# The last two of 32 attention heads in halves of the tokens, with the running sum of the output put into PSUM by TensorE

### What is the reference?

```python
# x: 1024 tokens x 512; 32 heads of 128; 8 experts, 2 for each token
h = layernorm(x)
q, k, v = silu(h @ qkv_w.T)            # 32 heads
for blk in blocks:                      # linear attention with decay, in order of tokens
    scores = (q_blk @ k_blk.T) * diag_decay
    attn_blk = scores @ v_blk + (q_blk * q_decay) @ kv
    kv = kv * block_decay + (k_blk * k_decay).T @ v_blk
xf = attn * rsqrt(mean(attn * attn) + eps)          # over all 32 heads
x2 = x + sigmoid(h @ gate_w.T) * (norm_w * xf) @ out_w.T
n = layernorm(x2)
top = top_k(n @ W_gate + b_gate, 2)
out = x2 + mean over top of relu(n @ W_e + b_e)
```

### Which lines change?

The loop ends one pair of phases earlier. Phase 30 is written out, and behind it heads 30 (`GA`) and 31 (`GB`) are attended first for tokens 0 to 511 and then for tokens 512 to 1023; head 31 is projected in the order q, k, gate of the first half, then of the second. The output of heads 28 and 29 (`old_tile`) goes on adding to `yacc` on VectorE; heads 30 and 31 (`new_tile`) add into a PSUM bank in which `base_tile` has put `yacc`, now for all eight tiles. The chunks use one set of buffers. The order of the loads of expert weights, of the routing of each pair of tiles, and the number of VectorE instructions in the root and in the routing change too.

```diff
-LAST = HEADS + 2
+LAST = HEADS + 1
+BY_HALF = [("q", 0), ("k", 0), ("g", 0), ("q", 1), ("k", 1), ("g", 1)]
-        ps_y = [ps_vo, ps_proj[0], ps_proj[1]]
+        ps_y = [ps_proj[0], ps_proj[1], ps_proj[0], ps_proj[1], ps_vo, ps_proj[0], ps_t, ps_kv]
@@ SP: loads of the expert weights, 1 MB for each half of an expert
-            for e in range(EXPERTS):
-                sp.dma_start(*whole(weh, 0, e)).then_inc(we_in[e], 16)
-            sp.wait_ge(s_done, TILES * HEADS)
...
-            for e in range(LATE):
-                sp.dma_start(*whole(wel, 1, e)).then_inc(we_in[e], 16)
-            for t in range(TILES):
-                sp.wait_ge(x2_ready, t + 1)
-                sp.dma_start(out[t * P:(t + 1) * P, :], xs[:, t, :]).then_inc(out_sent, 16)
-            sp.wait_ge(y_done, PAIRED + TILES)
-            for e in range(LATE, EXPERTS):
-                sp.dma_start(*whole(wel, 1, e)).then_inc(we_in[e], 16)
+            sp.wait_ge(proj_done, BANKS * HEADS)
+            sp.wait_ge(piece_sent, 32 * HEADS)
+            expert(2)
+            sp.wait_ge(y_done, PAIRED)
+            expert(0)
+            expert(1)
+            for t in range(G1):
+                store(t)
+            sp.wait_ge(o_done, 2 * HEADS)
+            sp.wait_ge(gt_ready, 2 * HEADS)
+            for e in range(3, LATE):
+                expert(e)
+            for t in range(G1, TILES):
+                store(t)
+            sp.wait_ge(y_last, TILES)
             sp.dma_start(be[:, :, :].rearrange("p e h -> p (e h)"),
...
             for n in range(AHEAD):
                 sp.dma_start(rows[n][:, :], slots_at[places[n]]).then_inc(rows_in[n], 16)
+            for e in range(LATE, EXPERTS):
+                expert(e)
@@ GpSimd
-            for t in range(G1, TILES):
-                pool.wait_ge(y_scaled, t - G1 + 1)
-                nc.gpsimd.tensor_tensor(xs[:, t, :], xs[:, t, :], yacc[:, t, 0:HID], ALU.add).then_inc(y_based, 1)
@@ VectorE: the root, and the choice of experts
-                link(nc.vector.tensor_tensor(tmp[:, cols], tmp[:, cols], var[:, cols], ALU.mult))
-                link(nc.vector.tensor_scalar(tmp[:, cols], tmp[:, cols], -0.5, 1.5, ALU.mult, ALU.add))
-                link(nc.vector.tensor_tensor(dst[:, cols], inv[:, cols], tmp[:, cols], ALU.mult))
+                link(nc.vector.scalar_tensor_tensor(tmp[:, cols], tmp[:, cols], -0.5 * times, var[:, cols],
+                                                    ALU.mult, ALU.mult))
+                return nc.vector.scalar_tensor_tensor(dst[:, cols], tmp[:, cols], 1.5 * times, inv[:, cols],
+                                                      ALU.add, ALU.mult)
-                link(nc.vector.tensor_tensor(more[:, :, :, :], other, own, ALU.is_gt))
-                link(nc.vector.tensor_tensor(same[:, :, :, :], other, own, ALU.is_equal))
-                link(nc.vector.tensor_tensor(same[:, :, :, :], same[:, :, :, :],
-                                             lower.unsqueeze(1).broadcast_to(grid), ALU.mult))
-                link(nc.vector.tensor_tensor(more[:, :, :, :], more[:, :, :, :], same[:, :, :, :], ALU.add))
+                link(nc.vector.tensor_tensor(more[:, :, :, :], other, own, ALU.subtract))
+                link(nc.vector.tensor_tensor(more[:, :, :, :], more[:, :, :, :],
+                                             lower.unsqueeze(1).broadcast_to(grid), ALU.is_ge))
@@ VectorE: the order of the second half
+            rms(0)
+            weighted(GA, 4)
+            x2(0)
+            state(GA, 4)
+            weighted(GA, 5)
+            x2(1)
+            group_var(0)
+            state(GA, 5)
+            add_old(6)
+            weighted(GA, 6)
             group_norm(0)
+            state(GA, 6)
+            weighted(GA, 7)
+            x2(2)
+            add_old(7)
+            last_gated(GA, 1)
+            last_gated_lo(GA, 1)
+            weighted(GB, 4)
+            x2(3)
+            state(GB, 4)
+            group_var(1)
+            weighted(GB, 5)
+            group_norm(1)
+            state(GB, 5)
+            weighted(GB, 6)
+            choose(0)
+            state(GB, 6)
+            weighted(GB, 7)
+            place(0)
+            last_gated(GB, 1)
+            last_gated_lo(GB, 1)
+            choose(1)
             rms(1)
+            x2(4)
+            place(1)
+            x2(5)
+            group_var(2)
+            x2(6)
             group_norm(2)
+            x2(7)
+            group_var(3)
             group_norm(3)
@@ TensorE
+            def base_tile(t):
...
+                nc.tensor.matmul(ps_y[t][:, :], ident[:, :], yacc[:, t, 0:HID], start=True, stop=False)
+            def new_tile(t):
...
+                pair_tile(ps_y[t], 0, t, False).then_inc(y_last, 1)
+            for s in range(G1):
+                scores(GA, s)
+                projected(3 * s, 3 * s + 3)
+                attended(GA, s)
+                old_tile(s)
+            for s in range(G1):
+                scores(GB, s)
+                projected(12 + 2 * s, 14 + 2 * s)
+                attended(GB, s)
+                if s == 0:
+                    old_tile(4)
+            projected(20, 24)
+            old_tile(5)
             base_tile(0)
+            rms(0)
+            new_tile(0)
+            scores(GA, 4)
             base_tile(1)
+            new_tile(1)
+            attended(GA, 4)
+            scores(GA, 5)
+            old_tile(6)
+            attended(GA, 5)
+            scores(GA, 6)
             base_tile(2)
+            new_tile(2)
+            attended(GA, 6)
+            scores(GA, 7)
+            old_tile(7)
+            attended(GA, 7)
             base_tile(3)
+            new_tile(3)
+            scores(GB, 4)
             turn_x2(0)
+            attended(GB, 4)
+            scores(GB, 5)
+            base_tile(4)
             turn_x2(1)
+            attended(GB, 5)
             logits(0)
             logits(1)
+            scores(GB, 6)
+            base_tile(5)
+            attended(GB, 6)
+            scores(GB, 7)
             turn_x2(2)
+            attended(GB, 7)
+            base_tile(6)
             place(0)
             place(1)
+            turn_x2(3)
+            base_tile(7)
             logits(2)
             logits(3)
+            rms(1)
+            new_tile(4)
+            new_tile(5)
             place(2)
             place(3)
+            new_tile(6)
+            new_tile(7)
```

More of the change, by code:

```diff
@@ L74, in flags @@
         g = self.base
-        return 1 <= g <= HEADS, g < HEADS, self.half == 1 and 3 <= g < HEADS, g >= 2
+        return g >= 1, True, self.half == 1 and g >= 3, g >= 2
 def need(eng, semaphore, value):
@@ L276, in layer, with chunk, chunk_kv, half @@
         GROUPS = TILES // G2
-        WLAST = LAST // 2
-        TAIL = (HEADS - 1) * TILES
-        PAIRED = (HEADS // 2 - 1) * TILES
+        GA, GB = HEADS - 2, HEADS - 1
+        OLD = (HEADS // 2 - 2) * TILES
+        PAIRED = OLD + TILES
+        SEQ = [(h, s) for k in range(2) for h in (GA, GB) for s in range(k * G1, (k + 1) * G1)]
+        SEQ_KV = [(h, s) for h, s in SEQ if s < KVN]
         PRE = 2
         LATE = 6
-        ps_y = [ps_vo, ps_proj[0], ps_proj[1]]
[L284 to L288, removed]
+        ps_y = [ps_proj[0], ps_proj[1], ps_proj[0], ps_proj[1], ps_vo, ps_proj[0], ps_t, ps_kv]
+        def chunk(h, s):
+            return TILES * GA + SEQ.index((h, s))
+        def chunk_kv(h, s):
+            return KVN * GA + SEQ_KV.index((h, s))
+        def half(h, k):
+            return 2 * GA + 2 * k + h - GA if h >= GA else 2 * h + k
+        def bank(what, th):
+            return BANKS * GB + BY_HALF.index((what, th)) + 1
         def loop(engine):
-            return nc.Fori(0, (HEADS - FIRST) // 2, engines=[engine], hint_back_edge=True)
+            return nc.Fori(0, (HEADS - FIRST) // 2 - 1, engines=[engine], hint_back_edge=True)
         @block.sync
@@ L320, in phase @@
                     sp.dma_start(piece[:, :], experts[g.times(1)]).then_inc(piece_in, 16)
-                    need(sp, w_lo[j], g.pair(HC, HC))
-                    sp.dma_start(raw[j][:, :, :], weights[g.times(1, 2)]).then_inc(raw_in[j], 16)
+                    if g.reg is not None or g.base < HEADS - 1:
+                        need(sp, w_lo[j], g.pair(HC, HC))
+                        sp.dma_start(raw[j][:, :, :], weights[g.times(1, 2)]).then_inc(raw_in[j], 16)
                     for k in range(2):
@@ L568, in phase @@
                         nc.scalar.activation(piece_hi[:, :], piece[:, :], ACT.Copy).then_inc(piece_hi_ready, 1)
[L569 to L572, removed]
+                    if s % 2 == 0:
                         if s == 0:
@@ L623, in turned @@
                     act.wait_ge(logit_done, t - 1)
-                nc.scalar.activation(xT[t % 2][:, :, :], ps_o[t % 2][:, :].rearrange("p (c i) -> p c i", i=P),
+                nc.scalar.activation(xT[t % 2][:, :, :], ps_o[t % 2 if t >= G1 else 0][:, :].rearrange("p (c i) -> p c i", i=P),
```

(188 more changed lines are left out.)

324 lines of the change are left out of this document (148 added, 176 removed).

### What does the profiler show before the change?

One profiled execution on the slowest core, in us unless ns is written; L12 is line 12 of the kernel. 1 busy time (PEld: TensorE's weight loads), 2 busy tenths in 40 slices (PEclk: granted clock), 3 DMA queues, 4 the chain that ended last, 5 costly groups with the idle time before them and its releaser, 6 DMA issues.

```text
span 1305.0 us, 22020 instructions
## 1 busy us (share of the span) xinstructions
PE 1245.7 (95%) x7324; PEld 1087.5 (83%) x7324; DVE 509.4 (39%) x1075; ACT 449.8 (34%) x922; POOL 292.3 (22%) x226
## 2 busy tenths in 40 slices
PE   5999999999999999999999999999999999983986
PEld 4898888889898988888888989898888888773765
DVE  6234334343434333433434343433343343475332
ACT  4333333333333333333333333333333333341222
POOL 3222112122122211211212212221121121224243
PEclk9999999999999999999999999999999999995898
DMA  8222221122222222222112222222222211498586
GB/s 284 85 86 85 86 79 59 60 73 85 85 85 85 85 69 84 85 85 77 59 58 76 85 85 85 85 85 68 85 85 85 77 60 58 145 387 317 121 152 102
DMA packets 53933, 132.98 MB, mean 102 GB/s; under 512 B 6608, under 2 KB 10832, under 8 KB 49424
## 3 DMA queue, kind: packets, MB, share of 16 engines
q1 hardware_dynamic: 49200, 122.09, 28.7%
q0 software_dynamic: 4704, 10.52, 4.5%
HBM read 84.44 MB, written 48.15 MB: 102 GB/s over the span
## 4 chain that ended last, share of the span: by engine, by line
PE 88%; DMA 4%; DVE 3%; issue 2%; ACT 1%; POOLq 1%; POOL 0%; SPq 0%; DVEq 0%; ACTq 0%
PE ps_proj L953 14%; PE ps_proj L955 14%; PE ps_proj L954 14%; PE ps_vo L955 9%; PE ps_vo L953 9%; PE ps_vo L954 9%; PE ps_o L1022 4%; PE ps_s L980 4%; PE ps_o L1027 4%; PE ps_kv L1017 4%; PE ps_t L978 2%; DMA out<-relu,rows 2%; DMA out<-sq,rows 1%; DMA xs<-x 1%; DVE stats L693 1%
## 5 line engine op out<-in xcount | busy, mean ns | idle before, releaser
L953 PE MATMUL ps_proj<-xl,wh 128*128 128x512 f32 x768 | 324.2, 422 | 1.9 <-DVE xl L710 1.9
L955 PE MATMUL ps_proj<-xh,wl 128*128 128x512 f32 x768 | 302.4, 394 | 0.0
L954 PE MATMUL ps_proj<-xh,wh 128*128 128x512 f32 x768 | 300.3, 391 | 0.0
L533 ACT ACTIVATE kn<-ps_t,cst 128x128 f32<-128x128 f32 x222 | 81.8, 368 | 450.8 <-PE ps_t L978 445.2
L752 DVE TENSOR_TENSOR pm<-ps_s,cst 128x128 f32<-128x128 f32 x254 | 74.0, 291 | 351.6 <-PE ps_s L980 351.3
L431 POOL TENSOR_TENSOR qdT<-qT,cst 128x512 f32<-128x512 f32 x64 | 97.7, 1526 | 396.2 <-ACT qT L565 209.1
L955 PEld LDWEIGHTS ps_proj<-xh,wl 128*128 128x128 f32 x768 | 144.5, 188 | 33.9
L953 PEld LDWEIGHTS ps_proj<-xl,wh 128*128 128x128 f32 x768 | 145.6, 190 | 24.0 <-DVE xl L710 2.8
L954 PEld LDWEIGHTS ps_proj<-xh,wh 128*128 128x128 f32 x768 | 145.8, 190 | 22.7
L419 POOL TENSOR_TENSOR sqacc<-sqacc,sq 128x512 f32<-128x512 f32 x64 | 82.7, 1293 | 363.9 <-ACT sq L517 363.9
L953 PE MATMUL ps_vo<-wl,xh 128*128 128x256 f32 x512 | 154.3, 301 | 0.0
(11 more groups left out here) (175 smaller groups left out, 1911.9 us busy)
## 6 DMA issues: line engine op xcount, KB each, us to landing
raw<-weights SPq DMA_DIRECT2D x34, 1280.0 KB, 7.0
slots_at<-blank SPq DMA_DIRECT2D x64, 258.0 KB, 7.2
piece<-experts SPq DMA_DIRECT2D x32, 256.0 KB, 2.8
pieces_hi<-piece_hi SPq DMA_DIRECT2D x32, 256.0 KB, 2.0
pieces_lo<-piece_lo SPq DMA_DIRECT2D x32, 256.0 KB, 2.0
weh<-pieces_hi SPq DMA_DIRECT2D x8, 1024.0 KB, 13.9
wel<-pieces_lo SPq DMA_DIRECT2D x8, 1024.0 KB, 13.3
rows<-slots_at SPq DMA_DIRECT2D x23, 258.0 KB, 3.6
```

The costliest lines, as they stand in the source:

```text
L533: nc.scalar.activation(kn[:, :], pst[:, 0:HD], ACT.Copy, scale=cst[prev][:, KD:KD + 1]).then_inc(kn_ready, 1)
L953: nc.tensor.matmul(ps, stat[0], mov[1], start=first, stop=False)
L954: nc.tensor.matmul(ps, stat[0], mov[0], start=False, stop=False)
L955: return nc.tensor.matmul(ps, stat[1], mov[0], start=False, stop=last)
```

### How fast was the old version?

| | before |
|---|---|
| median of 3 | 1309.5 us (1308.27 to 1309.97) |
| profiled execution | 1306.82 us, span 1305.0 us |
| TensorE, weight load | 1245.7 us (95%), 1087.5 us (83%) |
| VectorE, ScalarE, GpSimd | 509.4, 449.8, 292.3 us |
| chain that ended last | PE 88%, DMA 4%, VectorE 3%, issue 2%, ScalarE 1% |

### What happened to the run time?

Run time stayed within half a per cent, up by 0.26%.

| | before | after |
|---|---|---|
| median of 20 each | 1309.34 us (1306.78 to 1312.4) | 1312.69 us (1308.16 to 1317.29) |
| ratio, 95% interval | | 1.0026 [1.0017, 1.0034] |
| profiled execution | 1306.82 us, span 1305.0 | 1311.11 us, span 1309.3 |
| TensorE busy | 1245.7 us | 1253.4 us |
| VectorE, ScalarE, GpSimd busy | 509.4, 449.8, 292.3 us | 499.1, 445.1, 286.6 us |

The change costs 3.35 us, a quarter of a per cent, and the executions spread wider than before. VectorE has 10 us less to do and TensorE nearly 8 more. The records give every execution's granted TensorE clock as a mean over the span: of the 20 after, the two at 0.980 took 1308.16 and 1308.62 us, the four at 0.974 took 1313.88 to 1317.29 us.

What follows compares the result with a forecast made beforehand. TensorE bounds up to the last head, then VectorE: its 47 us become about 56, the plan comes near 1191 to 1195 instead of 1197, the wait shrinks 2 or 3. Some 5 to 6 us off: 1304 us, 1293 to 1314.

Steps and rivals of the forecast that it cites:

- Four more base tiles on TensorE: From the last head's projection on: almost no TensorE work removed, four base tiles added at 0.86 us each in the chain.
- The first part: From 1100 us, the last head's projection: about 34.5 us as before, ending with half of both heads' chunks still open.
- Then VectorE is again the chain: After the first part: VectorE's 47 us lose about 4, gain 7 to 12 for chunks and about 4 for additions, gating.
- The wait of 11.6 us shrinks by 2 or 3: From plan to gathered rows: 2 or 3 us less, with rows requested earlier and the 7.4 us scatter meeting less traffic.
- Rows ahead of the last 4 MB of weights save: Before the experts: rows are asked for ahead of the last 4 MB of weights, part of the 2 or 3 us.
- The stage of the experts stays: From the experts' start to the end: no change in time claimed.
- The strongest way to the other side: VectorE's fixed order makes eight late chunks cost about 4.5 us each, 36 in all, end near 1314 us; slower 0.21.

### Why was the prediction wrong?

Forecast were 5 to 6 us less (1304 us, 1293 to 1314, 60% for faster); measured were 3.35 us more, 1312.69 us. The time lies in the range, but on the wrong side of the kernel before.

The main cause of the measured loss is TensorE's clock in the routing. In the changed kernel's profile it was granted 0.50 for 6.8 us from 1155.2 and again for 6.8 us from 1168.8 (in the kernel before, twice for 3.4 us), and the last scatter of tokens was issued at 1200.85 us, 2.5 us later than before. The same work, from the first tile's running sum put into PSUM to the last output tile of heads 30 and 31, took in the profiled executions:

| kernel | stretches at half clock in it | start of the first and of the last matmul, us |
|---|---|---|
| changed kernel | two, 6.8 us each | 1132.70, 1178.11: 45.4 |
| report of the weights moved ahead | two, 6.8 us each | 1134.28, 1179.91: 45.6 |
| 29 throw-away matmuls in the stalls, report moved ahead | one, 6.8 us | 1133.37, 1176.14: 42.8 |
| 29 throw-away matmuls in the stalls | none | 1132.40, 1172.06: 39.7 |
| the same filling, 6 MB of weights behind the rows and the report ahead | none | 1132.80, 1172.38: 39.6 |
| turning of tiles ahead in the last steps, no filling | none | 1132.34, 1171.54: 39.2 |

The last matmul in the timelines of the changed kernel, with the filling and the report, and with the filling alone:

```profile
1178.11 0.39 PE L1141 MATMUL ps_kv<-wh,gl 128*128 128x512 f32 x1
1176.14 0.39 PE L1144 MATMUL ps_kv<-wh,gl 128*128 128x512 f32 x1
1172.06 0.39 PE L1141 MATMUL ps_kv<-wh,gl 128*128 128x512 f32 x1
```

Each stretch at half clock costs about 3 us, with and without the filling. With the filling the last scatter was issued at 1195.03, and the ratio fell from 1.0026 to 1.0008 [0.9999, 1.0017] (2.4 us). What is left, 0.0008, is within the noise. A candidate for it is SyncE's order: TensorE waited 3.5 us for a report that the weights of its first expert were there, because the report stood behind four load issues. But with the report moved ahead alone the ratio was 1.0020 [1.0007, 1.0032], and with the filling too it was 0.9997 [0.9988, 1.0007]; each interval overlaps that of the same kernel without that move. With both edits the kernel is level with the one before: no loss and no gain.

Step by step:

- *Four more base tiles on TensorE, 0.86 us each.* Right as a count. Left out, the kernel took the same ratio, 1.0027, but at a lower clock (all six executions at 0.974 or 0.975, one stretch at half clock of 10.2 us). The six executions of the changed kernel at that mean clock had a median 2 us longer, so a cost of up to 2 us is not ruled out.
- *The first part takes about 34.5 us.* The forecast names no row for it. It was near: from 1100 to 1132.86, where the running sum of the first tile went in, are 32.9 us.
- *"Then VectorE is again the chain", about 56 us, and the plan (the table of which rows go to which expert) ready near 1191 to 1195.* This is the step that failed. Its own terms add up to 54 to 59 us and a plan at 1188.5 to 1193.5. Measured were 67 us, and the plan was ready at 1199.8, against 1197.35 before. VectorE was busy 6.53 of 10 us between 1170 and 1180, not 9.14, and of the chain of waits between 1133 and 1195, 62 us, only about 7 are VectorE's: it is mostly TensorE's base tiles, chunks, output tiles, turning and logits, with the stretches at half clock. The sum of operations was not far off: with no fall of the clock before 1174 (the turning of tiles ahead, no filling) the plan came at 1192.3, 60 us behind the first running sum, and with the filling at 1194.0. What the forecast lacked was that work moved from VectorE's shadow onto TensorE runs there at either of two speeds. It had a clock of 0.93 and of 0.50 before it, in the rows from 1170 and from 1190 us, named only the second, beside an engine that was nearly idle, and put the price of the clock at nothing.
- *The wait of 11.6 us shrinks by 2 or 3, as the scatter meets less traffic.* It shrank by 1.4 us in the changed kernel's profile (from the plan at 1199.8 to the rows turned at 1210.01), where the plan was late, and it grew to 14.5 us with the plan at 1194.36 (filling and report ahead). There the first load of rows came 10.7 us behind the scatter's last issue; with 6 MB of weights put behind the rows it came 3.76 us behind, at the same time of issue. The traffic was not less: the loads now wait for later work, so that the DMA engines stood idle around 1143 and 1165 us and were full from 1170 to 1200. So an earlier plan is swallowed by the queued weights, and this is why even the kernel with filling and early report gains nothing: its experts started at 1211.69, before at 1211.78. The Trainium skill, "DMA: Bandwidth & Descriptors", section "Queues, rings and completion order", says, where it describes the queues of SyncE and ScalarE, that a DMA's semaphore write lands only after every earlier write of that DMA engine, across its queues. That fits 3.76 against 10.7 us, though the scatter here is GpSimd's; no run here separates it from plain sharing of bandwidth.
- *Rows ahead of the last 4 MB of weights save.* The forecast saw only the data's order and not that SyncE also reports. The four issues took 4.5 us on its queue, and the first expert matmul came 3.57 us behind the start of the instruction that writes its operand; with the report moved ahead it came 0.95 us behind.
- *The stage of the experts stays.* Right for the changed kernel: 93.9 us against 93.2. With the report moved ahead it took 97.5 and 95.8 us.
- *The strongest way to the other side, each late chunk at 4.5 us behind VectorE's updates.* The side was right and the mechanism was not. Between the base tile of 1132.86 and the squares at 1167.69 lie 34.8 us, near its 36, but TensorE stood still for only about 2 of them, behind copies by ScalarE and not behind VectorE's updates of tiles. The first of these copies began 2.4 us after ScalarE's last work, and the profile shows no reason for that.

What stays open: what decides in one execution, and not in the next, that the half clock follows a stall; what brings the second fall near 1169, which followed matmuls of 8 and 2 columns in the changed kernel and did not come, behind the same matmuls, in three other profiles, one of them without the filling; and what the report's order is worth in time.

### What carries over to other kernels?

Work moved onto TensorE to relieve another engine should be priced at both clocks where the stretch has stalls of a microsecond or two; if the executions spread, look at the mean clock of each before any cause is sought in the order of the work, because one profile shows only one of the outcomes. Before a chain is shortened, ask what else must be there at its end: here weights whose loads had been issued earlier held back the small transfer that mattered, and 3 us won on the engines came to nothing. Look at what stands ahead of a report to another engine in its queue: behind four load issues TensorE waited 3.5 us for it, though whether that costs time at the end is not shown here.

### What did the runs show of the hardware?

- The same stall (0.63 to 0.74 of 2 us busy near 1153) was followed by 0.50 of the clock in one execution and by 1.00 in another; 29 matmuls of throw-away work made the time 2.4 us shorter, and eleven executions spread over 2.6 us where the twenty without them spread over 9.1.
- A stretch of 6.8 us at a granted clock of 0.50 made the same TensorE work about 3 us longer: 45.4 us with two such stretches, 42.8 with one, 39.2 and 39.7 with none.
- A scattered store of 258 KB, issued at the same time in two kernels, was followed by the dependent load after 3.76 us or 10.7 us; the difference between the kernels is whether 6 MB of other loads were issued ahead of it or behind.
- SyncE took 4.5 us to issue four loads of 1 MB one after the other: 0.43, 0.62, 1.07 and 2.21 us. Six of them, from 1167.06 on in the changed kernel, took 14.4 us, the last 9.97.
